# Layer norm, cross attention and feature mixing fused into one block of a Perceiver layer

### Which function is being tuned?

```python
e  = layernorm(x)                       # encoder_hc
q  = context                            # decoder_hq
Sim = (e @ w1)[:, :, None] + (q @ w2)[:, None, :] + einsum('bid,bjd->bij', e * w3, q) + b_sim
A   = softmax(Sim, axis=2)
hq_hat = einsum('bij,bjd->bid', A, q)
Batt = softmax(max(Sim, axis=2), axis=1)
hc_bar = einsum('bi,bid->bd', Batt, e)  # one row a batch, broadcast to hc_hat
x = x + concat([e, hq_hat, e * hq_hat, e * hc_hat]) @ W_qv + b_qv
n2 = layernorm(x)                       # input of the self attention
```

### Which lines change?

The three blocks become one. Only the first batch's two tiles of x are normalised and transposed ahead of the first score; those of the next batch are made during the current one's slots 6 to 11. The softmax keeps a running minimum of the negated maximum: from a batch's second set on, the accumulated result is multiplied by a correction and the new product added, so no join is left. The mixing of batch b, with the norm behind it, is cut into steps that stand in slots 0 to 15 of batch b + 1; the last batch's steps run behind the last slot. Probabilities' transposes and all mixing steps take turns in two PSUM banks. Maximum and sum over partitions, made on GpSimd before, are made by transposes and a matmul with ones. Context arrives in half sets through rings of three, where two whole sets were held, and all slots are written out without a loop.

```diff
--- before
+++ after
-def stage_norm1(nc, g, dram):
...
-def stage_cross(nc, g, dram):
...
-def stage_mix(nc, g, dram):
...
+RING = 3
+PAIRSETS = B * IT * CS
...
+def stage_front(nc, g, dram):
...
+        pS = m.psum("pS", [P, IT, SET])
+        ring = [m.psum(f"ring{i}", [P, KT, N]) for i in range(2)]
+        pO = [m.psum(f"pO{i}", [P, 512]) for i in range(IT)]
...
+        rawT, rawN = m.sb("rawT", [P, RING, KT, HALF]), m.sb("rawN", [P, RING, JR // 2, D])
...
+        prob = [m.sb(f"prob{i}", [P, SET]) for i in range(3)]
...
+        def take(what, sem, count):
+            bank[what] = len(order) % 2
+            freed[what] = (s[sem], count)
+            order.append(what)
+        take(("eT", 0), "eT_ok", 1)
+        for k in range(LAST):
+            b, j = k // SLOTS, k % SLOTS
+            if 0 <= k - 4 < ALL:
+                take(("u", k - 4), "ptl_ok", k - 3)
+            if j == 0 and b >= 2:
+                take(("nT", b - 2), "nTl_ok", b - 1)
+            if j == 1 and 1 <= b <= B:
+                take(("rm", b - 1), "nb_ok", b)
+            if j == 3 and b == 0:
+                take(("ew", 0), "ew_ok", 1)
+            if j == 3 and 1 <= b <= B:
+                take(("hc", b - 1), "hcT_ok", b)
+            if j == 5 and b == 0:
+                take(("table",), "table_ok", 1)
+            if j == 7 and 1 <= b <= B:
+                take(("hqT", b - 1), "eh_raw_ok", b)
+            if j == 9 and b < B - 1:
+                take(("eT", b + 1), "eT_ok", b + 2)
+            if j == 11 and b < B - 1:
+                take(("ew", b + 1), "ew_ok", b + 2)
+            if j in (12, 13) and 1 <= b <= B:
+                take(("mix", b - 1, j - 12), "x1_ok", IT * (b - 1) + j - 11)
...
             def _(sp):
+                def fetch_T(h):
+                    if h >= RING:
+                        if h - RING < 2:
+                            sp.wait_ge(s["first_l"], h - RING + 1)
+                        else:
+                            sp.wait_ge(s["cTl_ok"], h - RING - 1)
+                    cols = slice(h % 2 * HALF, (h % 2 + 1) * HALF)
+                    sp.dma_start(rawT[:, h % RING, :, :], dram["ctxT"][h // 2][:, :, cols]).then_inc(T_in[h % RING], 16)
+                def fetch_N(h):
+                    if h >= RING:
+                        sp.wait_ge(s["cNl_ok"], h - RING + 1)
+                    rows = slice(h % 2 * JR // 2, (h % 2 + 1) * JR // 2)
+                    sp.dma_start(rawN[:, h % RING, :, :], dram["ctxN"][h // 2][:, rows, :]).then_inc(N_in[h % RING], 16)
+                x_rows = dram["x"].rearrange("b (t p) d -> p (b t) d", p=P)
+                sp.dma_start(g.x[:, 0:IT, :], x_rows[:, 0:IT, :]).then_inc(x_in[0], 16)
+                fetch_T(0)
+                sp.dma_start(wcol[:, :, :], dram["wcol"]).then_inc(s["wcol_in"], 16)
...
+                fetch_T(3)
+                fetch_N(2)
...
+                for h in range(3, 2 * B * CS):
+                    if h > 3:
+                        fetch_T(h)
+                    fetch_N(h)
+                sp.wait_ge(s["table_ok"], 1)
                 sp.dma_start(dram["bias_table"].rearrange("q h (r c) -> (q h) r c", c=SPAN),
+                             table[:, :].unsqueeze(1).broadcast_to([H, P, SPAN])).then_inc(g.table_out, 16)
+                sp.wait_ge(s["hcT_ok"], B)
                 for n in range(2):
...
             def _(pe):
+                def enter(what):
+                    r = order.index(what)
+                    if r >= 2:
+                        pe.wait_ge(*freed[order[r - 2]])
+                    return ring[bank[what]]
+                def turn(src, what, done):
+                    out = enter(what)
                     for kt in range(KT):
                         for it in range(IT):
+                            mm = pe.transpose(out[:, kt, it * P:(it + 1) * P], src[:, it, kt * P:(kt + 1) * P], g.ident[:, :])
+                    mm.then_inc(s[done], 1)
...
+                def turn_prob(u):
+                    n = u // 2
+                    pe.wait_ge(s["exp_ok"], n + 1)
+                    out = enter(("u", u))
+                    for r in range(4):
+                        c0 = (u % 2 * 4 + r) * P
+                        mm = pe.transpose(out[:, r // 2, r % 2 * P:(r % 2 + 1) * P], prob[n % 3][:, c0:c0 + P], g.ident[:, :])
+                    mm.then_inc(s["turned"], 1)
...
+                def spread_rm(b):
+                    pe.wait_ge(s["rm_ok"], b + 1)
+                    out = enter(("rm", b))
+                    for it in range(IT):
+                        mm = pe.transpose(out[:, 0, it * P:(it + 1) * P], rm[:, IT * b + it:IT * b + it + 1].broadcast_to([P, P]),
+                                          g.ident[:, :])
+                    mm.then_inc(s["rm_turned"], 1)
...
+                def mix(b, it):
                     tok = slice(it * P, (it + 1) * P)
                     if it == 0:
+                        pe.wait_ge(s["eTl_ok"], b + 1)
+                        pe.wait_ge(s["w14l_ok"], b + 1)
                         pe.wait_ge(s["wml_ok"], 1)
+                    out = enter(("mix", b, it))[:, 0, :]
+                    for kt in range(KT):
+                        three_passes(pe, out, [a[:, kt, tok] for a in eTs], [a[:, kt, :] for a in w14], kt == 0, False)
+                    if it == 0:
                         pe.wait_ge(s["hqTl_ok"], b + 1)
                     for kt in range(KT):
+                        three_passes(pe, out, [a[:, kt, tok] for a in hqT], [a[:, kt, :] for a in wm], False, False)
                     if it == 0:
                         pe.wait_ge(s["ehl_ok"], b + 1)
                     for kt in range(KT):
+                        mm = three_passes(pe, out, [a[:, kt, tok] for a in eh], [a[:, KT + kt, :] for a in wm], False, kt == KT - 1)
                     mm.then_inc(s["mixed"], 1)
+                pe.wait_ge(s["ident_ok"], 2)
+                turn_e(0)
+                for k in range(LAST):
+                    b, j = k // SLOTS, k % SLOTS
+                    if 0 <= k - 4 < ALL:
+                        turn_prob(k - 4)
+                    if 0 <= k - 5 < ALL:
+                        multiply(k - 5)
+                    if k < ALL:
+                        score(k)
+                    if j == 0 and b >= 2:
+                        pe.wait_ge(s["n2_ok"], IT * (b - 1))
+                        turn(n2, ("nT", b - 2), "n2_turned")
+                    if j == 1 and 1 <= b <= B:
+                        spread_rm(b - 1)
+                    if j == 3 and b == 0:
+                        dot_w1(0)
+                    if j == 3 and 1 <= b <= B:
+                        pe.wait_ge(s["ones_ok"], 1)
+                        gather_hc(b - 1)
+                    if j == 5 and b == 0:
+                        pe.wait_ge(s["oh_in"], 32)
+                        pe.matmul(enter(("table",))[0:H, :, :].rearrange("p k n -> p (k n)"), rel[:, :], onehot,
+                                  start=True, stop=True).then_inc(s["table_done"], 1)
+                    if j == 7 and 1 <= b <= B:
+                        pe.wait_ge(s["hq_ok"], IT * b)
+                        turn(hq, ("hqT", b - 1), "hq_turned")
+                    if j == 9 and b < B - 1:
+                        turn_e(b + 1)
+                    if j == 11 and b < B - 1:
+                        dot_w1(b + 1)
+                    if j in (12, 13) and 1 <= b <= B:
+                        mix(b - 1, j - 12)
...
+                def soften(n):
+                    act.wait_ge(s["neg_ok"], n + 1)
+                    if n >= 3:
+                        act.wait_ge(s["turned"], 2 * n - 4)
+                    act.activation(prob[n % 3][:, :], pS[:, n % 2, :], ACT.Exp, bias=negm[:, n:n + 1],
+                                   accum_out=sums[:, n:n + 1]).then_inc(s["exp_ok"], 1)
+                    if n % 8 >= 2:
+                        act.activation(corr[:, n:n + 1], negm[:, n - 2:n - 1], ACT.Exp, bias=negm[:, n:n + 1],
+                                       scale=-1.0).then_inc(s["corr_ok"], 1)
...
+                    if j == 6 and 1 <= b <= B:
+                        act.wait_ge(s["rl_ok"], IT * b)
+                        if b >= 2:
+                            act.wait_ge(s["hq_turned"], b - 1)
+                        for it in range(IT):
+                            t = IT * (b - 1) + it
+                            act.activation(hq[:, it, :], acc[(b - 1) % 2][:, it, :], ACT.Copy,
+                                           scale=rl[:, t:t + 1]).then_inc(s["hq_ok"], 1)
+                    if j == 7 and 1 <= b <= B:
...
+                def top(n):
+                    dve.wait_ge(s["scored"], 2 * n + 2)
+                    dve.reduce_max(maxes[:, n:n + 1], pS[:, n % 2, :], AX.X).then_inc(s["maxed"], 1)
+                    dve.wait_ge(s["maxed"], n + 1)
+                    if n % 8 < 2:
```

(257 more changed lines are left out.)

687 lines of the change are left out of this document (198 added, 489 removed).

### Where does the old version spend its time?

How to read it: one execution, slowest core, us unless ns; L and a number is a source line. 1 busy time by engine, 2 the same in 40 slices (tenths; PEclk the granted TensorE clock), 3 DMA queues, 4 the chain that set the end, 5 groups by cost and what they waited for, 6 DMA issues and landing times. The chain is left out here.

```text
span 737.9 us, 12360 instructions
## 1 busy us (share of the span) xinstructions
PE 612.5 (83%) x4078; PEld 535.0 (73%) x4078; DVE 468.6 (63%) x1101; ACT 388.4 (53%) x752; POOL 358.5 (49%) x280
## 2 busy tenths in 40 slices
PE   3799988988998856749899999996697699899970
PEld 1598967876897756738678888875694598799960
DVE  5746485577558436752489999998458588433333
ACT  3466644654663513222489999987314406166620
POOL 2677655674775323322244455533175274235545
PEclk9899999999999985969999999999898999999995
DMA  8253432241537870002111111201334012436435
GB/s 295 71 214 120 202 135 114 114 155 72 223 118 179 100 109 21 1 8 85 58 37 37 36 36 36 78 1 58 121 146 171 1 58 92 149 97 227 157 112 149
DMA packets 28870, 77.34 MB, mean 105 GB/s; under 512 B 3776, under 2 KB 15744, under 8 KB 23968
## 3 DMA queue, kind: packets, MB, share of 16 engines
q1 hardware_dynamic: 27296, 72.66, 30.9%
q0 software_dynamic: 1536, 4.20, 2.1%
HBM read 60.92 MB, written 15.93 MB: 104 GB/s over the span
## 5 line engine op out<-in xcount | busy, mean ns | idle before, releaser
L352 POOL TENSOR_TENSOR cross_cNl<-sets_rawN,cross_cNh 128x1024 fp32r<-128x1024 f32 x32 | 77.2, 2414 | 48.0 <-ACT cross_cNh L303 47.6
L427 DVE TENSOR_TENSOR cross_ptl<-cross_pT,cross_pth 128x512 fp32r<-128x512 f32 x64 | 44.1, 690 | 85.8 <-ACT cross_pth L317 85.6
L345 POOL TENSOR_TENSOR sets_cTl<-sets_rawT,sets_cTh 128x1024 fp32r<-128x1024 f32 x30 | 72.8, 2427 | 48.1 <-ACT sets_cTh L296 47.7
L77 PE MATMUL cross_pO<-cross_cNh,cross_pth 128*128 128x256 f32 x256 | 79.1, 309 | 11.4 <-DVE cross_ptl L427 11.4
L1001 POOL TENSOR_SCALAR all_lent<-all_lent,heads_recip 128x256 f32<-128x256 f32 x90 | 46.2, 527 | 79.9 <-DVE heads_recip L1040 79.9
L330 ACT ACTIVATE cross_prob<-cross_pS,cross_negmax 128x1024 f32<-128x1024 f32 x32 | 35.7, 1115 | 85.0 <-DVE cross_negmax L442 83.3
L79 PE MATMUL cross_pO<-cross_cNh,cross_ptl 128*128 128x256 f32 x256 | 73.6, 288 | 0.0
L78 PE MATMUL cross_pO<-cross_cNl,cross_pth 128*128 128x256 f32 x256 | 73.6, 287 | 0.0
L954 ACT ACTIVATE all_lent<-all_lent,heads_negmax 128x256 f32<-128x256 f32 x128 | 63.2, 498 | 0.1
L77 PEld LDWEIGHTS cross_pO<-cross_cNh,cross_pth 128*128 128x128 f32 x256 | 49.6, 194 | 14.7 <-DVE cross_ptl L427 13.1
L77 PE MATMUL cross_pS<-sets_cTh,cross_qh 128*128 128x512 f32 x128 | 53.4, 417 | 5.8 <-DVE cross_ql L383 5.8
(11 more groups left out here) (300 smaller groups left out, 1998.9 us busy)
## 6 DMA issues: line engine op xcount, KB each, us to landing
sets_rawT<-ctxT SPq DMA_DIRECT2D x16, 1024.0 KB, 6.6
sets_rawN<-ctxN SPq DMA_DIRECT2D x16, 1024.0 KB, 4.9
bias_table<-cr_table SPq DMA_DIRECT2D x1, 4096.0 KB, 47.0
at_room<-fc SPq DMA_DIRECT2D x8, 512.0 KB, 4.0
exp_down_raw<-fc SPq DMA_DIRECT2D x8, 512.0 KB, 5.1
heads_bias<-bias_table SPq DMA_DIRECT2D x8, 384.0 KB, 3.3
places<-out_zeros SPq DMA_DIRECT2D x8, 320.0 KB, 8.3
all_x<-Wqk SPq DMA_DIRECT2D x8, 256.0 KB, 3.2
```

The lines of the kernel that those rows point to most:

```text
L77: pe.matmul(out, lhs[0], rhs[0], start=start, stop=False)
L345: pool.tensor_tensor(cT[i][1][:, :, cols], rawT[i][:, :, cols], cT[i][0][:, :, cols].bitcast(F32), ALU.subtract).then_inc(s["cTl_ok"], 1)
L352: pool.tensor_tensor(cN[i][1][:, rows, :], rawN[i][:, rows, :], cN[i][0][:, rows, :].bitcast(F32), ALU.subtract).then_inc(s["cNl_ok"], 1)
L427: dve.tensor_tensor(pt[u % 2][1][:, :, :], pT[u % 2][:, :, :], pt[u % 2][0][:, :, :].bitcast(F32), ALU.subtract).then_inc(s["ptl_ok"], 1)
```

### What were the times without the change?

| what | value |
|---|---|
| measured time, median of 3 runs | 742.54 us (741.99 to 743.18) |
| profiled execution, span | 737.9 us |
| TensorE busy over the span | 612.5 us (83%) |
| VectorE busy | 468.6 us (63%) |
| ScalarE busy | 388.4 us (53%) |
| GpSimd busy | 358.5 us (49%) |
| first score matmul of the cross attention starts | 19.28 us |
| last product of the cross attention ends | 267.76 us |
| first matmul of the self attention's values starts | 328.18 us |

### Did it help?

The kernel now needs 1.6% more time.

The changed kernel takes 754.5 us (median of 4 runs, 751.88 to 756.23), the kernel before 742.86 us beside it; the ratio is 1.0158 with a 95% interval of 1.0139 to 1.0178. It is slower by 1.6%, where 706 us were forecast.

The account below looks back on a forecast made before the run. TensorE was taken to set the cross attention's pace: 12 + 222 + 23 + 10 = 267 us to the slots' end, plus 20 and about 4 to the values, 291 instead of 328 us; 36 us less gives 706 us, range 697 to 720.

Parts of the forecast that it names:

- The head: Start of the cross attention up to the first score matmul: forecast to start near 12 us instead of 19.28 us.
- The tail: From the slots' end to the values' first matmul: last batch's chain 20 us plus about 4 us, against 60.4 us before.
- The work on TensorE: Busy time in the slots: 222 us of products, about 19 us of three batches' mixing, some 4 us of small transposes and matmuls.
- the idle time in the slots: TensorE's idle time in the cross attention's slots: 10 of 25 us were expected to stay.
- their forecast of 255 us: Length of the slots in the cross attention: 222 us products, 23 us mixing and small work, 10 us idle.
- the old waits: Waits at every change of batch, from joins and the single query buffer; their removal was to leave 10 of 25 us idle.
- The strongest way to the other side: In the slots: 32 half sets each 1.2 us late, or mixing steps blocking as much; 38 us back, about 744 us; slower 0.04.
- the smaller ring: Context loads in half sets: named as the way half sets could each come 1.2 us late, giving back 38 us.
- a load is issued about two slots ahead of its use: Context loads in the slots: a half set's request was taken to precede use by about two slots; a whole set landed in 6.6 us.
- 328 less 291: Time to the first matmul of the values: 291 us forecast instead of 328 us, taken as 36 us less.

### Why was the prediction wrong?

The cause: the changed kernel is slower because TensorE stands still for 47 us of its 308.5 us of slots and works at a lower clock behind these stalls. The stalls have two sources of similar weight, and both lie in the order in which a queue or an engine is given its work. First, the load queue asks for transposed half sets behind row half sets whose buffers are not yet free. Asking for the transposed ones two half sets ahead, and nothing else, takes the time from 754.5 to 734.0 us. Second, ScalarE and VectorE empty the two shared PSUM banks late in a slot. Emptying them first, and nothing else, takes it from 754.5 to 727.95 us. Both together give 710.93 us, 4.2% below the kernel before and inside the forecast range of 697 to 720 us; TensorE's idle time in the slots is then 16.4 us.

Point by point:

- The head was right: with two tiles instead of eight ahead of it, the first score was forecast at 12 us and starts at 11.92 us.
- The tail was right: one batch's chain and the step to the values were forecast at 24 us and took 21.0 us, where four batches and the barrier had taken 60.4 us.
- The work on TensorE was right: 222 us of products and 23 us of mixing were forecast, and with both orders changed it is busy for 247.5 us at a clock of 0.98. In the changed kernel the same work takes 261.3 us at a clock of 0.92.
- The step that failed is the idle time in the slots: "Of the 25 us of idle time I expect 10 to stay". 47 us were measured. The slots exceed their forecast of 255 us by 53.5 us: 37 us are idle time above the 10 us, and 16 us are busy time above the forecast 245 us, at the lower clock. The forecast counted the old waits that the change removes and put nothing into the sum for new ones. Waits for a shared bank come to 35.6 us of the 47: a bank is free when the last engine that reads it is done, which is VectorE for the attended and the normalised rows (25.9 us) and ScalarE for the next batch's rows and the table (9.7 us). In slot 8 the copy of the attended rows stood behind a context copy, an exponential and a normalisation. Not all of the 35.6 us is the banks' cost: with them emptied first, the transposes that had waited 7.7 us for the normalised rows' bank wait nearly as long for their own input.
- The strongest way to the other side was named rightly in kind: half sets that come too late, or mixing steps that block the in-order engines, at a price of 38 us. Both came at once, and the time went 48.5 us over the forecast; a slower kernel had been given a chance of 4%. The reason given, the smaller ring, is not what the runs show: with the ring of three as it is, another order of the requests alone cut ScalarE's wait for the loads in the slots from 37.4 to 6.1 us. A larger ring was not run. The premise that a load is issued about two slots ahead of its use failed: the median was 5.5 us, little over one slot of 4.8 us, and the half set that held up slot 8 was requested 19.5 us after its buffer came free.
- The two sources feed each other. In slot 8 TensorE stood 6.78 us for the bank of the attended rows, and 3.69 us of the chain to it was ScalarE's wait for a late half set. With the loads in time the longest of these waits is 4.3 us.
- A slip in the sum: 328 less 291 is 37 us, where the forecast took off 36. It changes nothing.

Left open: in the profiles the part behind the first matmul of the values takes 413.1 us in the changed kernel (754.5 - 341.43) and 409.7 us in the kernel before (737.9 - 328.18), though its code is the same. With either order changed, or both, it takes 413.1 to 413.4 us, so its length does not hang on the stalls ahead of it. The 3.4 us arise in the mixture of experts, whose first matmul with the experts' weights (ffn_pH) comes 234.2 us behind the values' first matmul after the change and 234.7 us before it; why is not known. The profile of before is also a fast one: its span of 737.9 us lies below the 738.1 to 742.8 us of 14 later runs of that kernel. Of the 8.9 us by which the slots with both edits still exceed the forecast 255 us, 6.4 us are idle time and 2.5 us busy time; nothing was run on them.

### What carries over to other kernels?

In this kernel two orders cost 43.6 us of 754.5 us together. A queue that serves two rings should ask for buffers in the order in which they come free, not in the order in which the data are paired. When side work is placed between the steps of a full engine and shares its buffers, the first thing to move is not the side work but whatever gives the shared buffer back, ahead of everything that can wait a slot. A forecast for such a change needs one line per shared buffer: who empties it last, and what stands before that in that engine's order.

### What was not expected of the hardware?

Half a load took far more than half the time: the transposed half set of 512 KB took 5.2 us to land (median of 32 loads), the whole set of 1024 KB 6.6 us (median of 16). Size alone is not measured by this. The half sets also come in smaller packets (37040 of 37727 packets of the whole execution are under 8 KB, 23968 of 28870 before), and most loads of either kind were issued within 1 us behind a row load on the same queue; a whole set that was issued alone landed in 4.8 us. On these numbers, here, a ring of halves needs nearly the lead of a ring of wholes.

And waiting time is not cost: with the shared banks emptied first, ScalarE's wait for loads in the slots rose from 37.4 to 54.2 us while the kernel became 26.6 us faster.
